# A decoder layer in fp32: key projections moved one step ahead, and the split of query weights put behind the queries

**Trace summary.** One profiled execution on the slowest core, in us unless ns is written; L12 is line 12 of the kernel. 1 busy time (PEld: TensorE's weight loads), 2 busy tenths in 40 slices (PEclk: granted clock), 3 DMA queues, 4 the chain that ended last, 5 costly groups with the idle time before them and its releaser, 6 DMA issues.

```text
span 811.7 us, 14287 instructions
## 1 busy us (share of the span) xinstructions
PE 721.3 (89%) x5152; PEld 593.9 (73%) x5152; DVE 573.4 (71%) x904; ACT 364.2 (45%) x930; POOL 555.4 (68%) x505
## 2 busy tenths in 40 slices
PE   5488999987795899989989998998998998999594
PEld 5488999976674677777868877877777777887461
DVE  6646554557665667868768786686786876878987
ACT  4647766667323334434443342442443444334322
POOL 3787373678445867777696796787777869667336
PEclk9889999999997899999999999999999999999686
DMA  9102020031322120110101102012011010000002
GB/s 341 57 27 66 27 66 27 27 111 33 117 79 90 54 78 14 52 40 37 65 13 65 63 2 78 13 52 78 13 52 54 25 63 13 13 23 5 1 25 79
DMA packets 21970, 43.34 MB, mean 53 GB/s; under 512 B 2096, under 2 KB 10416, under 8 KB 19632
## 3 DMA queue, kind: packets, MB, share of 16 engines
q1 hardware_dynamic: 20496, 39.76, 14.5%
q0 software_dynamic: 1440, 3.15, 1.4%
HBM read 34.51 MB, written 6.29 MB: 50 GB/s over the span
## 4 chain that ended last, share of the span: by engine, by line
PE 51%; POOL 19%; DVE 16%; issue 10%; DMA 3%; ACT 2%; SPq 0%; POOLq 0%; DVEq 0%; ACTq 0%
PE bank L420 13%; PE bank L422 12%; PE bank L421 12%; PE bank L624 5%; POOL q2l_sb L1060 4%; POOL rot_sb L1199 3%; POOL wql_sb L1060 2%; POOL rest_sb L1060 2%; PE both L657 2%; POOL xn_sb L1060 2%; POOL rope_s_sb L1060 1%; PE bank L542 1%; DVE mx_sb L1532 1%; DVE s_sb L1529 1%; DVE xn_sb L1330 1%
## 5 line engine op out<-in xcount | busy, mean ns | idle before, releaser
L420 PE MATMUL bank<-xTh_sb,wqh_sb 128*128 128x512 f32 (+1 forms) x320 | 124.5, 389 | 0.0
L422 PE MATMUL bank<-xTh_sb,wql_sb 128*128 128x512 f32 (+1 forms) x320 | 120.1, 375 | 0.0
L421 PE MATMUL bank<-xTl_sb,wqh_sb 128*128 128x512 f32 (+1 forms) x320 | 120.1, 375 | 0.0
L420 PE MATMUL bank<-woh_sb,o2h_sb 128*128 128x512 f32 x256 | 104.4, 408 | 2.1 <-DVE o2l_sb L1438 2.1
L421 PE MATMUL bank<-wol_sb,o2h_sb 128*128 128x512 f32 x256 | 102.2, 399 | 0.0
L422 PE MATMUL bank<-woh_sb,o2l_sb 128*128 128x512 f32 x256 | 102.2, 399 | 0.0
L1444 DVE TENSOR_TENSOR x_sb<-x_sb,bank 128x512 f32<-128x512 f32 x64 | 43.9, 686 | 49.2 <-PE bank L422 48.7
L420 PEld LDWEIGHTS bank<-xTh_sb,wqh_sb 128*128 128x128 f32 x320 | 60.7, 190 | 11.9
L422 PEld LDWEIGHTS bank<-xTh_sb,wql_sb 128*128 128x128 f32 x320 | 60.7, 190 | 11.8
L624 PE MATMUL bank<-k2h_sb,q2h_sb 128*128 128x64 bf16 x256 | 47.0, 198 | 23.9 <-POOL q2l_sb L1060 23.9
L421 PEld LDWEIGHTS bank<-xTl_sb,wqh_sb 128*128 128x128 f32 x320 | 60.8, 190 | 10.0
(11 more groups left out here) (223 smaller groups left out, 2470.2 us busy)
## 6 DMA issues: line engine op xcount, KB each, us to landing
wq_raw_sb<-wq SPq DMA_DIRECT2D x9, 1024.0 KB, 5.2
wo_raw_sb<-wo SPq DMA_DIRECT2D x8, 1024.0 KB, 4.8
v_store<-stage_sb SPq DMA_DIRECT2D x32, 128.0 KB, 1.9
v_raw_sb<-v_store SPq DMA_DIRECT2D x16, 256.0 KB, 2.7
wk_raw_sb<-wk SPq DMA_DIRECT2D x9, 256.0 KB, 2.7
x_sb<-x SPq DMA_DIRECT2D x8, 256.0 KB, 7.1
ctx_raw_sb<-ctxT SPq DMA_DIRECT2D x2, 1024.0 KB, 12.1
wq_raw_sb<-wv SPq DMA_DIRECT2D x8, 256.0 KB, 6.1
```

What stands on the lines that cost most here:

```text
L420: nc.tensor.matmul(o, lhs[0], rhs[0], start=first, stop=False)
L421: nc.tensor.matmul(o, lhs[0], rhs[1], start=False, stop=False)
L422: return nc.tensor.matmul(o, lhs[1], rhs[0], start=False, stop=last)
```

**Starting point.**

- median of 3 runs: 814.08 us (813.18 to 815.10)
- profiled execution, its time: 813.53 us
- its span in the trace: 811.7 us
- TensorE (matmul) busy: 721.3 us, 89%
- VectorE busy: 573.4 us, 71%
- GpSimd busy: 555.4 us, 68%
- ScalarE busy: 364.2 us, 45%
- mean granted TensorE clock: 0.95 of full

**Computes.**

```python
x = x + attn(layernorm(x))              # 32 heads of 16, causal, 8 key/value heads, rotary
x = x + xattn(layernorm(x), ctx, mask)  # below
x = x + ffn_int8(layernorm(x))          # one 512 x 512 int8 product

def xattn(query, key, value, position_ids, mask):   # 32 heads of 128, 8 key/value heads
    q = rotary((query @ Wq), position_ids)          # 512 -> 4096
    k = rotary((key @ Wk), position_ids)            # 512 -> 1024
    v = value @ Wv                                  # 512 -> 1024
    scores = jnp.where(mask == 0, -1e9, q @ k.T / sqrt(128))
    return (softmax(scores) @ v) @ Wo               # 4096 -> 512
```

**Change tried.** In the second attention, TensorE projects the keys of step i + 1 in step i, ahead of the last of the four output blocks, and VectorE multiplies them there. GpSimd combines them and takes their first remainder ahead of `normalize2`, and ScalarE rounds them between its two exponentials. The low parts of the four query weight pieces, which stood between the queries' own parts, come behind all of these. The last step projects no further keys. Further up, the units that project the values start and end one step later, the low parts of the context go from GpSimd to VectorE, and the copy of the context into its later place is issued at step 14 and not at step 16 of the first attention, for which three tiles change their places.

```diff
-        units_early = {1: 0, 2: 2, 5: 6, 7: 9, 11: 14}
-        units_late = {1: 1, 2: 3, 3: 4, 4: 5, 5: 7, 6: 8, 7: 10, 8: 11, 9: 12, 10: 13, 11: 15}
-        pair_splits = {3: 1, 6: 2, 9: 3}
+        units_early = {2: 0, 3: 2, 6: 6, 9: 10, 12: 14}
+        units_late = {2: 1, 3: 3, 4: 4, 5: 5, 6: 7, 7: 8, 8: 9, 9: 11, 10: 12, 11: 13, 12: 15}
+        pair_splits = {4: 1, 7: 2, 10: 3}
...
@@ TensorE
+            def next_keys(i, hf, w):
+                if hf == 1:
+                    pe.wait_ge(w_lo, count(5 * (w + 1) + 7))
+                project2(i + 1, 1 - hf, 0)
...
-                projection(0)
                 if first:
+                    projection(0)
                     pe.wait_ge(ln_lo, 2 * NT - 2)
                     norm_transpose(2 * NT - 2)
                 projection(1)
+                projection(2)
                 if not first:
                     turn_probs2(i - 1, 0)
-                projection(2)
+                projection(3)
                 if not first:
                     turn_probs2(i - 1, 1)
-                projection(3)
-                if not first:
                     attend2(i - 1, 0)
                     attend2(i - 1, 1)
                 projection(4)
...
-                    for t in range(NO):
+                    for t in range(NO - 1):
                         project_out2(i - 1, t)
+                if first:
+                    pe.wait_ge(ctx_kept, 32)
+                if not last:
+                    next_keys(i, hf, w)
+                if not first:
+                    project_out2(i - 1, NO - 1)
                 scores2(i, first)
...
@@ ScalarE
-                    exponentials(i - 1)
+                    exponential(i - 1, 0)
+                query(0)
+                if not first:
+                    exponential(i - 1, 1)
                 next_piece(0)
+                middle(i, hf, 0)
+                next_piece(1)
                 if not first:
                     probs_hi(i - 1, 0)
-                next_piece(1)
-                query(0)
+                query(1)
...
@@ GpSimd
-                if n == B:
-                    pool.wait_ge(a1.score, 2 * B)
+                if n == B - 2:
+                    pool.wait_ge(a1.score, 2 * (B - QB))
                     pool.wait_ge(vg_mm, 4 * GP)
+                    pool.wait_ge(v_turn, NQ)
+                    for s in vg_kept:
+                        pool.wait_ge(s, 32 * 2 * GP)
                     for h in range(2):
                         nc.gpsimd.dma_start(c1T[h][:, :, :], ctx[1][h][:, :, :]).then_inc(ctx_kept, 16)
-                if n == 0:
-                    context_lo(0)
+                if n == 1:
                     pair_lo(0)
-                    context_lo(1)
...
+                combine(i, hf, 0)
+                remainder(i, hf, 0)
                 if not first:
                     normalize2(i - 1)
-                combine(i, hf, 0)
-                remainder(i, hf, 0)
+                lowest(i, hf, 0)
                 combine(i, hf, 1)
-                lowest(i, hf, 0)
                 next_piece(0)
                 remainder(i, hf, 1)
                 combine(i, hf, 2)
                 lowest(i, hf, 1)
-                next_piece(1)
                 remainder(i, hf, 2)
                 lowest(i, hf, 2)
-                next_piece(2)
                 remainder(i, hf, 3)
-                values_lo2(i, hf)
+                if not first:
+                    values_lo2(i, hf)
                 lowest(i, hf, 3)
                 remainder(i, hf, 4)
                 lowest(i, hf, 4)
                 if first:
                     power(2 * NT - 1)
-                next_piece(3)
-                next_piece(4)
+                    values_lo2(i, hf)
+                for n in range(1, NROPE):
+                    next_piece(n)
                 if hf == 0:
                     split_wo_rest(2 * i + 4)
...
@@ VectorE
-                turn(0)
+                if first:
+                    turn(0)
+                turn(1)
                 if not first:
                     probs_lo(i - 1, 0)
-                turn(1)
+                turn(2)
                 if not first:
                     probs_lo(i - 1, 1)
-                turn(2)
...
                 if last:
                     normalize3(0)
+                else:
+                    cos_next, sin_next = (t[:, half(1 - hf)].rearrange("p (b t) -> p b t", t=T) for t in (cos2, sin2))
+                    multiply(a2, i + 1, 1 - hf, 0, cos_next, [sin_next[0:64], sin_next[64:128]])
                 add(3)
```

More of the change, by code:

```diff
@@ L152, in build @@
             k1 = [[sb(early, f"k1{h}{i}", [P, QT], F32R) for h in "hl"] for i in range(2)]
-            v1 = [sb(early, f"v1{i}", [P, QB, P]) for i in range(2)]
+            v1_odd = sb(early, "v11", [P, QB, P])
             kd = [[sb(early, f"kd{h}{i}", [P, G, T], F32R) for h in "hl"] for i in range(2)]
@@ L160, in build @@
             o1 = [sb(early, f"o1{h}", [P, J, P], F32R) for h in "hl"]
+            v1 = [sb(early, "v10", [P, QB, P]), v1_odd]
             wv_raw = sb(early, "wv_raw", [P, NK, P])
@@ L168, in build @@
         with late:
-            c1T = [sb(late, f"c1T{h}", [P, NK, HT], F32R) for h in "hl"]
+            c1T_hi = sb(late, "c1Th", [P, NK, HT], F32R)
             cap2 = sb(late, "cap2", [P, B, T], BF16)
@@ L177, in build @@
             o2 = [[sb(late, f"o2{h}{i}", [P, 2 * J, 2, T], F32R) for h in "lh"][::-1] for i in range(2)]
+            v_raw = [sb(late, f"v_raw{i}", [P, HB // 2, P]) for i in range(2)]
             pT2 = [[sb(late, f"pT2{h}{i}", [P, 2, 2, P], F32R) for h in "hl"] for i in range(2)]
-            v_raw = [sb(late, f"v_raw{i}", [P, HB // 2, P]) for i in range(2)]
             sb(late, "apart", [P, 480])
+            c1T = [c1T_hi, sb(late, "c1Tl", [P, NK, HT], F32R)]
             cos2, sin2 = sb(late, "cos2", [P, TOK]), sb(late, "sin2", [P, TOK])
@@ L249, in build @@
         row_turns = {12: 0, 13: 1, 14: 2, 15: 3}
-        units_early = {1: 0, 2: 2, 5: 6, 7: 9, 11: 14}
-        units_late = {1: 1, 2: 3, 3: 4, 4: 5, 5: 7, 6: 8, 7: 10, 8: 11, 9: 12, 10: 13, 11: 15}
-        pair_splits = {3: 1, 6: 2, 9: 3}
+        units_early = {2: 0, 3: 2, 6: 6, 9: 10, 12: 14}
+        units_late = {2: 1, 3: 3, 4: 4, 5: 5, 6: 7, 7: 8, 8: 9, 9: 11, 10: 12, 11: 13, 12: 15}
+        pair_splits = {4: 1, 7: 2, 10: 3}
+        splits_hi = {B - 4: [1], B - 2: [2, 3], B - 1: [4], B: [5]}
+        splits_lo = {B - 3: [1], B - 1: [2, 3], B: [4], B + 1: [5]}
         block = common.enter_context(nc.Block())
@@ L332, in build, with load_k, load_q @@
         w_pieces = [pieces([wv[h], wk[h], wq[h]]) for h in range(2)]
+        def load_k(sp, w):
+            sp.dma_start(wk_raw[:, :, :], wk_in[w]).then_inc(wk_ld, 16)
+        def load_q(sp, w):
+            sp.dma_start(wq_raw[:, :, :], wq_in[w]).then_inc(wq_ld, 16)
         def load_kq(sp, w):
-            sp.dma_start(wk_raw[:, :, :], wk_in[w]).then_inc(wk_ld, 16)
-            sp.dma_start(wq_raw[:, :, :], wq_in[w]).then_inc(wq_ld, 16)
+            load_k(sp, w)
+            load_q(sp, w)
         def load_pair(sp, f):
@@ L365, in _ @@
             load_pair(sp, 1)
+            load_k(sp, 1)
             for u in range(4 * GP):
@@ L373, in _ @@
                     load_pair(sp, f + 2)
-            load_kq(sp, 1)
+            load_q(sp, 1)
             for s in vg_kept:
@@ L661, in attend2, with step2 @@
                     m.then_inc(a2.ou, 1)
-            def step2(i, hf, w, first=False):
+            def next_keys(i, hf, w):
+                if hf == 1:
+                    pe.wait_ge(w_lo, count(5 * (w + 1) + 7))
+                project2(i + 1, 1 - hf, 0)
+            def step2(i, hf, w, first=False, last=False):
                 def projection(n):
@@ L699, in _ @@
             step2(0, 0, 0, first=True)
-            pe.wait_ge(ctx_kept, 32)
             pe.wait_ge(ln_lo, 2 * NT)
@@ L705, in _ @@
                 step2(Step(g, 2, 2), 0, Step(g, 1, 1))
-            step2(STEPS2 - 1, 1, G - 1)
+            step2(STEPS2 - 1, 1, G - 1, last=True)
             last = STEPS2 - 1
@@ L851, in high @@
                     act.wait_ge(rope_late, count(2 * i + n - 2))
+                if n == 0 and above_zero(SC2 * i):
+                    act.wait_ge(a.score, count(SC2 * i))
                 src = rot[(n + hf) % 2][:, :]
@@ L922, in _ @@
                     context_hi(0)
+                if n == 1:
+                    context_hi(1)
                     pair_hi(0)
-                    context_hi(1)
                 if n in turns:
@@ L930, in _, with exponential @@
                     keep_rows(row_turns[n])
[L931 to L939, removed]
+                if n == B - 4:
+                    act.wait_ge(a1.proj, NPAIR * NQ)
+                for m in splits_hi.get(n, []):
+                    split_piece(m, 2)
+            def exponential(i, c):
+                act.wait_ge(a2.shifted, count(SC2 * i + c + 1))
+                s = s2[c][:, :, :, :]
```

(37 more changed lines are left out.)

**After the run.** About level: a run takes 0.49% more time than it did.

| | before | after |
|---|---|---|
| median | 813.36 us (6 runs) | 817.68 us (6 runs, 816.53 to 818.71) |
| ratio, after to before | | 1.0049, 95% interval 1.0036 to 1.0062 |
| span of the profiled execution | 811.7 us | 816.6 us |
| mean granted TensorE clock | 0.95 | 0.954 |

A forecast was written before the change was run, and what follows sets the result against it. TensorE, 89% busy, was taken to bound the kernel. The terms -15.3 + 12 - 2.8 + 2.5 - 4.2 - 1.7 - 4.5 summed to -14 us, giving 800 us, with a range of 790 to 812.

The forecast's parts named there:

- the units that project the values, moved one step later: Start of the first attention: half of TensorE's 8.6 us wait for the first values' low parts goes, -4.5 us.
- The queries' chain ahead of the scores: Odd steps of the second attention: TensorE's wait for the queries' last low part goes, -15.3 us.
- The price at the head of the odd steps: Second attention, 7 odd steps: combine, rounding and remainder make normalizing start 1.7 us later in each, +12 us.
- Steps 0 and 1 of the second attention: Next keys fill part of step 0's 8.6 us wait, -2.8 us; later normalization in step 1 takes back +2.5 us.
- The copy: Context copy, issued two steps earlier, is off the path: -4.2 us of TensorE's wait and -1.7 us of slow clock.
- the clock's term: Behind the context copy TensorE ran at 0.66 of its clock for 5 us; this goes, -1.7 us.
- The way to the other side: Odd steps: queries still end late, 15.3 us stay while 12 us come, about 815 us; chance of slower 0.09.

**Why the prediction was wrong.**

The prediction was 800 us, 14 us faster; measured were 817.68 us, 0.5% slower (ratio 1.0049). It missed its range and its direction. Its steps one by one:

**The main cause of the measured loss: the units that project the values, moved one step later.** The prediction counted 4.5 us of gain here: TensorE waited 8.6 us for the first values' weights, and with the unit one step later half of that was to go. That step failed, in sign too. The first unit was the only work that TensorE had while ScalarE took the exponentials of step 1. Moved behind them, it left a wait of 6.3 us for the exponentials, and since its weights were now split behind these exponentials, a second one of 7.4 us: 13.7 us for 8.6. The last two units, moved too, made a second loss that the prediction did not name: TensorE worked on them until 185.7 us and not only until 168.6 us, the next rows of the cosine and sine table were fetched late, and behind step 13 TensorE waited 4.1 us for them where it had waited 0.6 us, and ran on at the lower clock; the stretch between the maxima of steps 13 and 14 of the first attention took 15.0 us in place of 8.6. With the first attention's part of the change alone the kernel took 818.15 us, 0.66% more than before (0.44 to 0.88%); with the units back at their steps and all else of the change kept it took 811.92 us, 0.05% under before (0.20% under to 0.10% over), and this interval does not meet that of the changed kernel (0.36 to 0.62% over). So the shift of the units costs 0.54%, about 4.4 us, which is the whole loss; VectorE's new context work and the early copy, still there, don't cause it. In the traces of the two kernels 5.0 us of the difference lie ahead of the first attention's maximum of step 13 and 4.1 us between those of steps 13 and 14; some of this is won back later, and the spans differ by 6.5 us.

**The queries' chain ahead of the scores: right.** In the loop of the second attention the prediction said that the 15.3 us of TensorE's waits for the queries' last low part in the odd steps go. They went: from 300 to 740 us 14.0 us became none, and of 23.9 us in the span only 6.1 us in step 0 are left.

**The price at the head of the odd steps: right mechanism, too small.** The prediction put the keys' combine, rounding and remainder between the output weights and the normalization and took 1.7 us in each of seven odd steps, 12 us. Measured are 17.1 us of waits for the normalized probabilities less the 2.1 us of before: 15 us, 2.1 us a step. Most of the missing 0.4 us a step are the combine's, which took 1.74 us and not 1.29: it began at 404.34, while VectorE was in a subtraction of two SBUF operands that lasted from 403.33 to 404.94. That subtraction takes 1.61 us there, beside GpSimd's last low part of the output weights, which ended at 404.38, and 0.69 us where GpSimd rests. With the second attention's part alone the kernel took 812.68 us, ratio 1.0010 (0.9988 to 1.0031): gain and price cancel, where 3.3 us were to be left. That this combine is the price, with the rounding that waits for it, is shown by moving it alone ahead of the output weights, into idle time: the waits fell from 17.1 to 2.5 us and the kernel took 801.33 us, 1.4% under before.

On this the Trainium skill has a rule: in "SBUF — State Buffer", the section "SBUF: two separate sides", a VectorE operation with two SBUF inputs and a GpSimd operation that reads SBUF contend for one port pair, which the first to start locks for its whole instruction. This trace agrees: the subtraction that began beside the output weights grew from 0.69 to 1.61 us and ended 0.56 us after them, and the combine that began within the subtraction grew from 1.29 to 1.74 us.

**Steps 0 and 1 of the second attention: about as said.** 2.8 us were to go in step 0, as the keys fill part of the wait ahead of the scores, and 2.5 us to come back at the head of step 1. The wait ahead of the scores of step 0 fell from 8.6 to 6.1 us, and the longest wait for probabilities, the one of step 1, rose from 3.9 to 6.0 us.

**The copy: the wait went, most of the gain is not seen.** The prediction took off 4.2 us, as the copy of the context was issued two steps earlier, and 1.7 us for the clock behind it. TensorE's 4.2 us behind the copy are gone, as forecast. But 5.9 us of gain don't show in the medians: the kernel with the early copy and the units back (0.9995) and the one without any edit of the first attention (1.0010) differ by 0.15%, about 1.2 us, within their intervals. In their traces the first attention's maximum of step 13 comes at the same time (181.92 and 181.96 us). Up to the last maximum the former then loses 2.4 us, with 2.7 us of TensorE's waits for the rows of the table in place of 0.5; from there to the scores of step 0 it gains 3.0 us (58.5 against 61.5 us); at the scores of step 1 nothing is left (295.65 and 295.70 us). Whether the clock's term came stays open: from the last maximum to the scores of step 0 the mean granted clock is 0.88 in the former and 0.92 in the latter, but 0.94 in the changed kernel and 0.86 before. Which edit delays the rows with the units back is not shown.

**How the miss adds up.** As an estimate from these runs: the units were put at 4.5 us of gain and cost 4.4, the copy at 5.9 us and gave, together with the context's low parts on VectorE, about 1.2, and the second attention's part at 3.6 us (15.3 + 2.8 - 12 - 2.5) and gave none, 0.8 us of loss by its median ratio. That is 9 + 5 + 4 = 18 us, the distance between the forecast of 14 us faster and the measured 4 us slower.

**The way to the other side** that was named, the queries' chain still late, did not come; its figure of 815 us lies near the measured time by chance. The way that came was not named: the units' shift was read only for the wait that it might shorten and not for the wait that it had been filling.

**What to carry to other kernels.**

Before moving a piece of TensorE's work later because it waits, ask what TensorE does in its place: the wait behind it may be the one that it has been covering, and the two then stand in a row. Ask too what stands behind the piece in its new place: here the last units held up the fetch of the table's rows. An operation put ahead of another on an in-order engine is paid for by whoever waits for the second, so look for idle time of that engine further up: here the same combine cost about 2 us a step behind the output weights and next to nothing ahead of them. And a loop with one wait per period needs both the freed and the new wait priced, to tenths of a microsecond, as their difference is all that is left.

**What was not expected of the hardware.**

A wait of about 3 us in every step costs more than itself. With GpSimd normalizing ahead of the keys' work, and ScalarE taking the exponentials and the high parts of the probabilities ahead of its part of that work, the kernel took 870.67 us. TensorE waited 44.4 us (15 times up to 3.2 us) ahead of the second half of applying the probabilities. The mean granted clock fell from 0.954 in the changed kernel to 0.919, and the same 5152 matmuls were busy for 746.1 us in place of 719.8, which is about half of the 52.7 us by which the span grew. Right behind such a wait the matmuls that apply the probabilities (64 x 256) took 0.45 us, before it 0.28 us. The waits of 2.3 to 2.5 us in the odd steps before and after the change are not followed by it: the odd steps of 34.19 us before and of 33.85 us after have a mean granted clock of 1.00.
